# Gate logits as columns beside k, v in a bank of its own, and fused selection in the causal part of a gated cross-attention kernel

**Trace summary.** The page is one execution under the profiler, slowest core; times in us unless marked ns, Lnnn a source line. Parts: engine busy times, 40 slices in busy tenths (PEclk is TensorE's granted clock), DMA queues, the critical chain, the costliest instruction groups (busy, mean ns, idle before and its releaser), DMA issues.

```text
span 421.9 us, 9275 instructions
## 1 busy us (share of the span) xinstructions
PE 371.1 (88%) x3206; PEld 166.0 (39%) x3206; DVE 343.1 (81%) x881; ACT 270.8 (64%) x620; POOL 167.6 (40%) x298
## 2 busy tenths in 40 slices
PE   4547879999999999999999899988999999999864
PEld 2222323333333333333333344344564555455331
DVE  5458777999988899999999984348999999999941
ACT  3321157888888888888888776644566556566532
POOL 1774233244324442434310010113665666565533
PEclk9999999999999999999999999999999999999985
DMA  4497785967655737666365001201342333233210
GB/s 128 123 194 182 134 200 153 205 138 186 157 135 117 190 108 173 140 157 153 87 133 116 4 20 39 58 19 40 78 119 71 79 100 101 71 91 108 75 33 25
DMA packets 61174, 46.82 MB, mean 111 GB/s; under 512 B 19175, under 2 KB 56505, under 8 KB 61129
## 3 DMA queue, kind: packets, MB, share of 16 engines
q1 hardware_dynamic: 59876, 45.65, 45.9%
q10 hardware_dynamic: 1252, 0.59, 0.5%
HBM read 27.84 MB, written 17.92 MB: 108 GB/s over the span
## 4 chain that ended last, share of the span: by engine, by line
PE 56%; ACT 12%; issue 10%; DMA 6%; POOL 5%; DVE 5%; SPq 4%; ACTq 0%; POOLq 0%; DVEq 0%
PE psum L661 10%; PE psum L618 9%; PE psum L797 7%; ACT probs L968 5%; PE psum L831 4%; PE psum L809 4%; PE psum L835 3%; DMA pairs<-qk_levels 3%; POOL qk_f L512 3%; PE psum L850 3%; POOL qk_rest L518 3%; PE psum L857 2%; PE psum L646 2%; ACT qk_raw L905 2%; PE psum L678 2%
## 5 line engine op out<-in xcount | busy, mean ns | idle before, releaser
L1204 DVE TENSOR_REDUCE neg_max<-psum 128x2 f32<-128x512 f32 x256 | 168.5, 685 | 24.3 <-PE psum L618 22.8
L968 ACT ACTIVATE probs<-psum 128x512 f32<-128x512 f32 x256 | 148.5, 598 | 44.3 <-PE psum L646 41.9
L618 PE MATMUL psum<-stacks 54*128 54x256 bf16 x512 | 101.5, 293 | 7.7 <-DVE neg_max L1204 3.0
L646 PE MATMUL psum<-stacks 56*128 56x256 bf16 x512 | 99.6, 280 | 0.3
L661 PE MATMUL psum<-probs,v_cols 128*32 128x256 f32 x1024 | 83.1, 396 | 5.3 <-ACT pv_out L905 5.1
L618 PEld LDWEIGHTS psum<-stacks 54*128 54x128 bf16 x512 | 30.3, 97 | 86.7 <-DVE neg_max L1204 43.2
L1335 DVE TENSOR_REDUCE neg_max_f<-psum 128x4 f32<-128x512 f32 x64 | 43.7, 689 | 19.6 <-PE psum L835 19.6
L543 POOL TENSOR_SCALAR_AFFINE_SELECT probs_f<-probs_f 128x512 f32<-128x512 f32 x64 | 41.0, 652 | 25.5 <-ACT probs_f L1092 22.8
L512 POOL TENSOR_TENSOR qk_f<-qk_raw,mask_all 128x512 f32<-128x512 f32 x16 | 20.4, 1273 | 73.0 <-ACT qk_raw L905 73.0
L1092 ACT ACTIVATE probs_f<-psum 128x512 f32<-128x512 f32 x64 | 36.4, 595 | 5.6 <-PE psum L850 4.5
L661 PEld LDWEIGHTS psum<-probs,v_cols 128*32 128x32 f32 x1024 | 20.7, 108 | 33.9 <-issue 32.2
(11 more groups left out here) (127 smaller groups left out, 558.1 us busy)
## 6 DMA issues: line engine op xcount, KB each, us to landing
stacks<-pairs SPq DMA_DIRECT2D x32, 384.0 KB
pairs<-qk_levels SPq DMA_DIRECT2D x31, 192.0 KB, 2.2
pairs<-qk_levels SPq DMA_DIRECT2D x31, 128.0 KB, 2.1
qf_levels<-qf_lev SPq DMA_DIRECT2D x32, 96.0 KB, 1.9
qf_stack<-qf_levels SPq DMA_DIRECT2D x16, 192.0 KB, 2.8
xs<-in_x SPq DMA_DIRECT2D x16, 128.0 KB, 4.5
ctx<-in_ctx SPq DMA_DIRECT2D x16, 128.0 KB, 2.3
mask_all<-in_mask_Bx1x_fk SPq DMA_DIRECT2D x16, 128.0 KB, 4.1
```

Of the source, the lines that this page charges most:

```text
L618: last = mm(psum[:, bank_max[b.times(H, h) % len(bank_max)], t * C:(t + 1) * C], stacks[first:first + MAX_X, b.slot(RING), 0, h // 2, t * ...
L646: last = mm(psum[:, bank_exp[h % 2], t * C:(t + 1) * C], stacks[first:first + ROWS_X, b.slot(RING), 1, h // 2, t * P:(t + 1) * P], stacks[ ...
L968: nc.scalar.activation(probs[:, quad % 2, j, :], psum[:, bank_exp[e % 2], :], ACT.Exp)\
L1204: v.tensor_reduce(out=neg_max[:, nxt.slot(), h % 2, h // 2 * PT:(h // 2 + 1) * PT], in_=psum[:, bank_max[nxt.times(H, h) % len(bank_max)], ...
```

**Starting point.**

- median of 3 runs: 423.61 us (423.32 to 423.99)
- the profiled execution: 423.66 us, its span 421.9 us
- PE busy: 371.1 us (88%)
- DVE busy: 343.1 us (81%)
- ACT busy: 270.8 us (64%)
- POOL (GpSimd) busy: 167.6 us (40%)
- granted TensorE clock, mean: 0.983

**Reference program.**

```python
gating = softmax(x @ W_gate.T, axis=-1)              # x: layernorm of the residual
indicator = one_hot(argmax(gating, -1), 16)          # H = 16 heads, hd = 16
gating_top1 = indicator * max(gating, -1, keepdims=True)
q, k, v = split(x @ W_qkv.T, 3, axis=-1)             # 256 features each
k_shared = einsum('bth,bthd->btd', indicator, k)
v_shared = einsum('bth,bthd->btd', gating_top1, v)
att = einsum('bhqd,bkd->bhqk', q, k_shared) / sqrt(hd)
att = softmax(where(causal, att, -inf), axis=-1)
y = einsum('bhqk,bkd->bhqd', att, v_shared)
out = residual + tanh(g_ffn) * y
```

**Change tried.** The gate weights become 16 columns of the weight matrix that holds k, so that one projection writes k and the logits into bank A (272 columns), and the separate gate projection with its four matmuls per batch is gone. v is projected on its own into the upper half of bank C, after the turn of k, which now stands between the two projections. Columns of k and v are ordered feature by feature, with the heads innermost, so that the sum over heads reads neighbours. On DVE one operation compares with the top rank and multiplies by the columns, one for k and one for v; comparing logits and ranking them is also one operation. The tanh of the gate moves into the scaling of v, and EPS into an operation on GpSimd. The moments of a batch are taken one step earlier, the chain of k on DVE runs without other operations between its parts, and the choice of v stands ahead of the next step's first maxima. ACT copies the logits (negated) out of bank A after the middle level of q, and copies the maxima before the high level of q. The order within the ramp steps is adapted accordingly; this part and the removed code are cut from the diff here.

```diff
-        wfT = sb("wfT", [P, PT, 3 * C])
-        wgT = sb("wgT", [P, PT, H])
+        wfT = sb("wfT", [P, PT, 3 * C + H])
...
-            def inverse_std(r, ready, signal, b):
+            def inverse_std(r, mv, ready, signal, b):
                 pool.wait_ge(ready, b.times(1, 1))
-                nc.gpsimd.tensor_tensor(r[:, 1:2], r[:, 0:1], half_power[:, :], ALU.pow).then_inc(signal, 1)
+                chain(nc.gpsimd.tensor_scalar(r, mv[:, 1:2], EPS, None, ALU.add))
+                nc.gpsimd.tensor_tensor(r, r, half_power[:, :], ALU.pow).then_inc(signal, 1)
...
-            def f_project_kv(b):
-
-                reached(pe, S["f_selected"], b, 1)
+            def f_project_kg(b):
+                reached(pe, S["f_k_selected"], b, 1)
+                pe.wait_ge(S["f_xnT"], b.times(1, 1))
                 for c in range(PT):
-                    last = mm(psum[:, BANK_A, :], xnT[:, c, :], wfT[:, c, C:3 * C], start=(c == 0), stop=(c == PT - 1))
-                last.then_inc(S["f_kv_mm"], 1)
-
-            def f_project_gq(b):
+                    last = mm(psum[:, BANK_A, 0:C + H], xnT[:, c, :], wfT[:, c, K_COL:K_COL + C + H],
+                              start=(c == 0), stop=(c == PT - 1))
+                last.then_inc(S["f_kg_mm"], 1)
+            def f_project_v(b):
+                pe.wait_ge(S["f_q_copied"], b.times(1, 1))
+                for c in range(PT):
+                    last = mm(psum[:, BANK_C, C:2 * C], xnT[:, c, :], wfT[:, c, V_COL:V_COL + C],
+                              start=(c == 0), stop=(c == PT - 1))
+                last.then_inc(S["f_v_mm"], 1)
...
+                reached(pe, S["f_v_selected"], b, 1)
                 if b.c < 2:
                     pe.wait_ge(S["maxT_copied"], B - 1 + b.c)
-                for c in range(PT):
-                    mm(psum[:, BANK_C, PT * T:PT * T + H], xnT[:, c, :], wgT[:, c, :], start=(c == 0), stop=(c == PT - 1))
                 for t in range(PT):
                     for c in range(PT):
                         last = mm(psum[:, BANK_C, t * T:(t + 1) * T], wfT[:, c, t * P:(t + 1) * P], xnT[:, c, :],
                                   start=(c == 0), stop=(c == PT - 1))
-                last.then_inc(S["f_gq_mm"], 1)
+                last.then_inc(S["f_q_mm"], 1)
...
-                    if n == 2 and live(new):
+                    if n == 1 and live(new):
                         f_turn_x(new)
...
                 if live(s):
                     f_value_product(s)
                 if live(new):
-                    f_project_kv(new)
+                    f_project_kg(new)
                 if live(nxt2):
                     f_turn_k(nxt2)
+                if live(new):
+                    f_project_v(new)
...
                     elif part < 3:
-                        copy(wfT[:, :, part * C:(part + 1) * C],
-                             psum[:, BANK_D, :].rearrange("p (c o) -> p c o", c=PT)).then_inc(S["wf_copied"], 1)
+                        first = K_COL if part == 1 else V_COL
+                        for c in range(PT):
+                            copy(wfT[:, c, first:first + C].rearrange("p (d h) -> p h d", h=H),
+                                 psum[:, BANK_D, c * C:(c + 1) * C].rearrange("p (h d) -> p h d", h=H))\
+                                .then_inc(S["wf_copied"], 1)
...
             def f_copy_q(b):
-                act.wait_ge(S["f_gq_mm"], b.times(1, 1))
+                act.wait_ge(S["f_q_mm"], b.times(1, 1))
                 reached(act, S["f_q_low"], b, 1)
-                copy(logit[:, :], psum[:, BANK_C, PT * T:PT * T + H])
                 copy(qf_f[:, :], psum[:, BANK_C, 0:PT * T]).then_inc(S["f_q_copied"], 1)
+            def f_copy_logit(b):
+                act.wait_ge(S["f_kg_mm"], b.times(1, 1))
+                copy(neg_logit[:, :], psum[:, BANK_A, C:C + H], scale=-1.0).then_inc(S["f_logit_in"], 1)
...
-                    f_high_q(new)
                 if live(nxt):
                     f_copy_max(nxt)
+                if live(new):
+                    f_high_q(new)
                 if live(s):
                     f_copy_values(s)
                 if live(new):
                     f_mid_q(new)
+                    f_copy_logit(new)
                 if live(nxt2):
...
-            def moments(part, b, st, mv, r, signal, mark=None):
+            def moments(part, b, st, mv, signal, mark=None):
                 if part == 0:
                     return chain.mark(v.bn_stats(st, xs[:, b.index, :]))
-                if part == 1:
-                    chain.passed(mark)
-                    return chain.mark(v.bn_aggr(mv, st))
                 chain.passed(mark)
-                v.tensor_scalar(r[:, 0:1], mv[:, 1:2], EPS, None, ALU.add).then_inc(signal, 1)
+                v.bn_aggr(mv, st).then_inc(signal, 1)
...
                     return chain.mark(v.reciprocal(recip_f[:, :].rearrange("p (j g) -> p j g", j=GROUPS), rows[:, :, :, DF]))
-                if part == 1:
-                    chain.passed(mark)
-                    return chain.mark(v.tensor_scalar(recip_fg[:, :], recip_f[:, :], gates[:, 1:2], None, ALU.mult))
-                if part == 2:
-
-
-                    if b.c + 4 >= B:
-                        reached(dve, S["f_out_ready"], b, 1)
-                    chain.passed(mark)
-                    v.tensor_tensor(y_f[:, :].rearrange("p (g j d) -> p j g d", g=GROUPS, j=GROUPS), rows[:, :, :, 0:DF],
-                                    recip_fg[:, :].rearrange("p (j g) -> p j g", j=GROUPS).unsqueeze(3)
-                                    .to_broadcast([P, GROUPS, GROUPS, DF]), ALU.mult).then_inc(S["f_y_ready"], 1)
+                reached(dve, S["f_out_ready"], b, 1)
+                chain.passed(mark)
+                v.tensor_tensor(y_f[:, :].rearrange("p (g j d) -> p j g d", g=GROUPS, j=GROUPS), rows[:, :, :, 0:DF],
+                                recip_f[:, :].rearrange("p (j g) -> p j g", j=GROUPS).unsqueeze(3)
+                                .to_broadcast([P, GROUPS, GROUPS, DF]), ALU.mult).then_inc(S["f_y_ready"], 1)
             class Causal:
                 def __init__(self, s):
-                    self.before, self.nxt, self.nxt2, self.new = s + -1, s + 1, s + 2, s + 3
-                    self.head = self.stat = None
+                    self.before, self.nxt, self.nxt2, self.new, self.new2 = s + -1, s + 1, s + 2, s + 3, s + 4
+                    self.head = self.recip = None
                 def reduce_max(self, n):
                     nxt = self.nxt
...
+                def moments_next(self):
+                    new2 = self.new2
+                    if live(new2):
+                        if new2.c == 0:
+                            dve.wait_ge(S["causal_ready"], 1)
+                        stat = moments(0, new2, stats_f[:, :], meanvar_f[:, :], S["f_stats"])
+                        moments(1, new2, stats_f[:, :], meanvar_f[:, :], S["f_stats"], stat)
+                def normalise_new(self):
+                    new = self.new
+                    if live(new):
+                        reached(dve, S["f_xnT_mm"], new, 1)
+                        dve.wait_ge(S["f_rstd"], new.times(1, 1))
+                        normalise(new, xn_f, meanvar_f, rstd_f[:, :], S["f_xn"])
+                def top_logit(self):
                     nxt2 = self.nxt2
                     if live(nxt2):
+                        dve.wait_ge(S["f_logit_in"], nxt2.times(1, 1))
+                        v.tensor_reduce(out=top_neg[:, 0:1], in_=neg_logit[:, :], op=ALU.min, axis=AX.X)\
                             .then_inc(S["f_logit"], 1)
+                def rank_top(self):
+                    nxt2 = self.nxt2
                     if live(nxt2):
                         dve.wait_ge(S["f_logit"], nxt2.times(1, 1))
+                        head = chain.mark(v.scalar_tensor_tensor(rank[:, :], neg_logit[:, :], top_neg[:, 0:1],
+                                                                 first_head[:, :], ALU.is_le, ALU.mult))
+                        chain.passed(head)
+                        self.head = chain.mark(v.tensor_reduce(out=rank_top[:, :], in_=rank[:, :], op=ALU.max, axis=AX.X))
+                def rank_heads(self):
+                    self.top_logit()
+                    self.rank_top()
+                def choose(self, n, columns, signal):
+                    chain.passed(self.head)
+                    v.scalar_tensor_tensor(kv_sel[:, n], rank[:, :].unsqueeze(1).to_broadcast([P, DF, H]),
+                                           rank_top[:, 0:1], columns.rearrange("p (d h) -> p d h", h=H),
+                                           ALU.is_ge, ALU.mult).then_inc(signal, 1)
+                def choose_value(self):
+                    nxt2 = self.nxt2
+                    if live(nxt2):
+                        dve.wait_ge(S["f_v_mm"], nxt2.times(1, 1))
+                        if nxt2.c == 0:
+                            dve.wait_ge(S["maxT_copied"], B)
```

(141 more changed lines are left out.)

85 lines of the change are left out of this document (16 added, 69 removed).

**Effect.** The kernel now needs 0.74% more time.

The changed kernel took 428.42 us (median; 426.75 to 430.32), the kernel before 424.37 us beside it: 1.0074 times as long, 95% interval 1.0056 to 1.0092. It is slower by 0.7%, where 415 us was forecast. The profiled execution took 427.31 us, its span is 425.6 us.

The account below looks back on a forecast made before the run. TensorE bounded the step at 8.30 us, VectorE hardly freer and then the limit; 0.6 us saved in each of some 14 steps (8.4 us) plus zero to 1 us elsewhere gave 415.0 us, range 411.0 to 420.0.

Parts of the forecast that it names:

- TensorE loses 0.64 us per step and could go to 7.65 us: Steady causal step: gate projection gone (0.41 us), columns 0.06 more, 0.29 us copy of k off the path; step some 7.65 us.
- VectorE takes over as the limit: Steady causal step: once TensorE loses more work than VectorE, VectorE sets the pace, with steps of 7.7 us expected.
- VectorE needs 7.5 to 7.8 us: VectorE's work per causal step after the change: four small operations fewer (0.5 us), cheaper sums, dearer choices, 0.2 us of waits.
- The 7.9 us from which the estimate set out: VectorE's work per causal step before the change, from 18.94 us busy of 20.
- two choices: VectorE, causal step: the 0.679 us choice becomes two of an estimated 0.4 us each, 0.1 us more.
- Both sums: VectorE, causal step: the 0.985 us sum over heads becomes two that read neighbours, an estimated 0.2 us less in all.
- The unbroken chain of k: VectorE, causal step: waits between dependent operations in the chain of k give back perhaps 0.2 us.
- 0.6 us saved in each of some 14 steps: Causal part: steps of 7.7 us instead of 8.30, 8.4 us saved in all.
- zero to 1 us in the ramp and the cross-attention: Outside the steady steps: one small VectorE operation fewer per cross-attention batch and a reordered ramp, set at zero to 1 us.
- The way to the other side: Unbroken chain and v's choice before first maxima lengthen VectorE's loop 0.3 us beyond the old step, 428 us; slower given 0.09.

**Why the prediction was wrong.**

The main cause of the measured 0.7% is that VectorE, by now the limit, waits for GpSimd in three operations of every steady causal step, and the forecast had no term for such a wait. The subtraction in the layout of k (32 elements), the ranking of the heads (16) and the normalisation of x (256) take 0.69, 0.70 and 0.68 us. Where the two subtractions that split q and the residual addition on GpSimd work on one column, they take 0.20, 0.23 and 0.41. The three differences add up to 1.23 us, and the step fell by just that, from 9.03 to 7.80 us; the changed kernel then took 412.5 us instead of 428.4. The kernel before, with the same cut, took 421.8 us instead of about 424, and its step 8.20 us instead of 8.31. So without these waits a step would be 0.5 us shorter than before's; with them it is 0.72 us longer, 7.95 us over eleven steps, of which the ramp and the end gave 4.25 back.

- **TensorE loses 0.64 us per step and could go to 7.65 us: right.** With GpSimd's three operations on one column and independent VectorE operations put between the parts of k's layout, TensorE was busy 19.95 us of 20 at a step of 7.58 us.
- **VectorE takes over as the limit: right.** The chain of waits runs through it, and TensorE's busy time fell from 19.70 to 16.03 us of 20.
- **VectorE needs 7.5 to 7.8 us: this step failed; the step took 9.03 us.** What failed is to carry over the durations of operations that the diff merely moves, and so to put waits for GpSimd at nothing; they cost 1.23 us. A row gives what an operation took beside its neighbours of before: 0.18 us for the subtraction of k, which began after GpSimd's was over. The new order starts it 0.02 us after GpSimd's.
- **That the order without these waits took 7.80 us, the upper end of that estimate, is partly luck.** The 7.9 us from which the estimate set out held waits for GpSimd as well: the last subtraction of k took 0.55 us and the split of the maxima 0.46, against 0.18 and 0.17 in the changed kernel. So some 0.65 us fell away unforeseen. Other terms were too favourable: two choices at 0.477 us cost 0.28 us more than the one of 0.679 (0.1 estimated), VectorE waits some 0.15 us per step for the reciprocal standard deviation from GpSimd (put at nothing), and the chain of k cost more than 0.2. Both sums, at 0.76 us, came out as estimated.
- **The unbroken chain of k, four operations of which each needs the one before, costs perhaps 0.2 us: too low.** Putting the sum of v, the moments and y between its parts took 0.88 us off the step and 11.5 us off the kernel (416.9 us). Of the 0.88 us 0.42 are the subtraction of k, which now meets only the end of GpSimd's; about 0.46 are left to the chain. With the cut GpSimd work the same order gained only 0.22 us, but there TensorE, busy 19.95 us of 20, set the step.
- **0.6 us saved in each of some 14 steps, and zero to 1 us in the ramp and the cross-attention.** Only eleven steps ran at the steady pace; they lost 0.72 us each, 7.95 us in all. The stretch up to them was 1.80 us shorter, and the one behind them 2.45 us. These 4.25 us hide more than half of the loss. What in the ramp and the end brought them was not tried; in the last part the granted clock differed too (0.83 before and 1.00 after, from 400 to 410 us).
- **The way to the other side** was named: VectorE's loop 0.3 us longer than the old step, 428 us. That the time fits is luck: the step grew by 0.72 us, more than twice that, and the ramp and the end gave 4.25 us back. The reason given, the chain and the place of v's choice, leaves the waits for GpSimd out; the place of v's choice was not tried by itself.

That the wait hangs on the operands, and not on the fused form of the ranking, was shown by moving one of its two SBUF operands to PSUM, the memory that TensorE writes: 0.70 us became 0.22 beside the same residual addition, the step lost 0.48 us, and the complete kernel took 423.2 us, 0.9958 times before. The Trainium skill, page "SBUF — State Buffer", section "Who interferes with whom", says so: a VectorE instruction with two inputs from SBUF contends with a GpSimd instruction that reads SBUF. Their shared ports are by that section an exclusive lock, and the order of issue decides which of the two blocks. The trace agrees: the subtraction of k, begun 0.02 us behind GpSimd's, ended 0.04 us behind it. The same section counts `tensor_scalar`, in its two-port modes, among the contending ones. The normalisation of x, which reads one tensor from SBUF, is a `tensor_scalar` and took 0.68 us for 0.41, ending 0.15 us behind GpSimd's subtraction; that it ran in such a mode is not shown, and no run here changed its operands.

How the 1.23 us divide among the three is read from their durations; by a run of its own it is known for the ranking alone. That the new place of the two operations for the reciprocal standard deviation in GpSimd's order brings the later subtraction of q onto the normalisation is read from the timelines and was not tried by itself.

**What to carry to other kernels.**

When a diff reorders a full VectorE, put GpSimd's instructions beside the new order and ask of each VectorE operation with two SBUF tensors what runs at its start: a 16-element operation cost as much here as a 512-element maximum (0.70 and 0.69 us). An operand left in PSUM, or a few independent operations moved in front, takes the meeting away without less work (the first took the kernel from 428.4 to 423.2 us, the second, which also broke the chain of k, to 416.9). And ask anew what waits cost once the limit moves: the same three GpSimd operations cost 0.11 us per step while TensorE was the limit, and 1.23 us once VectorE was, with three of its operations meeting them.

**What the runs showed of the hardware.**

- In the changed order, beside a running GpSimd operation, VectorE's maxima out of PSUM (0.69 us), its choices with one operand in PSUM (0.477) and the ranking with one operand in PSUM (0.223) kept their length. The ranking (0.70 for 0.23) and the subtraction (0.69 for 0.20) with two SBUF tensors, and the normalisation from SBUF to SBUF (0.68 for 0.41), ran long. In the kernel before, two subtractions of 16 elements with two SBUF tensors did: one beside GpSimd's subtraction (0.55 for 0.18) and one beside its mask (0.46 for 0.17).
- Where VectorE's operations are independent the next one starts before the end of the one in front (the sum of v at 328.10 us, 0.39 long, y at 328.40); where it needs that result it mostly starts 0.02 to 0.04 us behind its end. That is about 0.1 us per dependent pair.
